# Three maxima over partitions: from one GpSimd instruction each to TensorE transposes and a VectorE row maximum

**Profile.** One profiled execution on the slowest core, in us unless ns is written; L12 is line 12 of the kernel. 1 busy time (PEld: TensorE's weight loads), 2 busy tenths in 40 slices (PEclk: granted clock), 3 DMA queues, 4 the chain that ended last, 5 costly groups with the idle time before them and its releaser, 6 DMA issues.

```text
span 807.7 us, 13657 instructions
## 1 busy us (share of the span) xinstructions
PE 619.7 (77%) x4488; PEld 355.7 (44%) x4488; DVE 636.9 (79%) x1227; ACT 364.1 (45%) x459; POOL 326.4 (40%) x332
## 2 busy tenths in 40 slices
PE   0550057889988998653899999999999169999997
PEld 0540035355554555442455555555545035444443
DVE  0799869588888898887588788788784789999990
ACT  0572157899999998941211211211211133333331
POOL 6845520445656555431311111111110356666631
PEclk9885569899999999985899999999999669999999
DMA  5843561122212222154300000000000001211111
GB/s 150 324 186 154 175 228 40 47 73 69 83 60 81 73 69 75 35 170 150 105 0 1 0 0 0 0 0 0 1 27 1 0 0 54 62 55 52 52 53 66
DMA packets 35827, 55.93 MB, mean 69 GB/s; under 512 B 6240, under 2 KB 20576, under 8 KB 35280
## 3 DMA queue, kind: packets, MB, share of 16 engines
q1 hardware_dynamic: 31648, 37.19, 14.6%
q0 software_dynamic: 4144, 18.29, 6.5%
HBM read 30.94 MB, written 18.22 MB: 61 GB/s over the span
## 4 chain that ended last, share of the span: by engine, by line
DVE 46%; PE 26%; issue 13%; ACT 8%; DMA 2%; POOL 2%; DVEq 1%; SPq 1%; POOLq 0%; ACTq 0%
PE PS L928 19%; DVE H L1372 4%; DVE XG L1661 3%; DVE XG L1662 3%; DVE mixed L1346 2%; DVE XG L1264 2%; ACT H L1094 2%; DVE H L1268 2%; DVE mixed L1697 2%; DVE w_gu L1300 2%; DVE H L1365 1%; POOL w_down L475 1%; DVE H L1279 1%; DVE XG L1268 1%; DVE h_blk L1583 1%
## 5 line engine op out<-in xcount | busy, mean ns | idle before, releaser
L928 PE MATMUL PS<-w_gu,mixed 128*128 128x464 f16 (+1 forms) x1152 | 229.6, 359 | 5.5 <-DVE mixed L1565 4.6
L928 PEld LDWEIGHTS PS<-w_gu,mixed 128*128 128x128 f16 x1152 | 112.2, 98 | 114.8 <-issue 8.2
L980 PE MATMUL PS<-w_down,qa_all 128*128 128x512 f16 (+1 forms) x352 | 105.2, 380 | 0.0
L512 POOL TENSOR_TENSOR H<-H 128x1024 f16<-128x1024 f32 x32 | 76.7, 2398 | 60.4 <-ACT H L1100 57.1
L1346 DVE TENSOR_REDUCE mixed<-PS 128x2 f32<-128x1024 f32 x64 | 77.9, 1217 | 9.6 <-PE PS L747 4.8
L571 POOL TENSOR_TENSOR qa_all<-qa_all,a_blk 128x512 f32<-128x512 f32 x16 | 16.9, 1057 | 155.6 <-DVE qa_all L1486 155.6
L1174 ACT ACTIVATE mixed<-PS,sc 128x464 f32<-128x464 f32 (+1 forms) x48 | 30.6, 638 | 104.7 <-PE PS L928 104.7
L1094 ACT ACTIVATE H<-PS 128x1024 f32<-128x1024 f32 x64 | 65.7, 1027 | 10.8 <-PE PS L772 10.0
L1572 DVE SCALAR_TENSOR_TENSOR H<-PS,sc,mixed 128x464 f32 (+3 forms) x48 | 33.3, 694 | 44.6 <-ACT mixed L1174 44.4
L1100 ACT CAST H<-H 128x1024 f16<-128x1024 f32 x64 | 67.1, 1048 | 1.5
L980 PE MATMUL PS<-w_down,mixed 128*128 128x512 f16 (+1 forms) x176 | 66.9, 380 | 0.0
(11 more groups left out here) (184 smaller groups left out, 1198.2 us busy)
## 6 DMA issues: line engine op xcount, KB each, us to landing
H<-XG SPq DMA_DIRECT2D x192, 32.0 KB, 1.8
wt_scratch<-H SPq DMA_DIRECT2D x10, 512.0 KB, 2.7
H<-in_x SPq DMA_DIRECT2D x16, 256.0 KB, 5.7
qa_all<-in_ctx_in SPq DMA_DIRECT2D x16, 256.0 KB, 2.7
x_scratch<-H SPq DMA_DIRECT2D x16, 256.0 KB, 2.0
xt_scratch<-H SPq DMA_DIRECT2D x16, 256.0 KB, 2.8
xg<-x_scratch SPq DMA_DIRECT2D x16, 256.0 KB, 2.7
out_y<-xg SPq DMA_DIRECT2D x16, 256.0 KB, 2.1
```

The source lines that it names most:

```text
L512: nc.gpsimd.tensor_tensor(p_lo[slot], p32[half], p_hi[slot], ALU.subtract).then_inc(p_lower_ready[half], 1)
L928: last = nc.tensor.matmul(PS[:, 2 * w + slot, 0:w_n], a[u][:, jt * P:(jt + 1) * P], b[:, cc:cc + w_n], start=(k == 0), stop=(k == 3 * NT - 1))
L980: last = nc.tensor.matmul(PS[:, 6 + u, :], a[u][0:r, it * P:(it + 1) * P], b[0:r, it * N:(it + 1) * N], start=(k == 0), stop=(k == 3 * IT ...
```

**Starting point.**

- median of 3 runs: 810.93 us (809.36 to 811.06)
- profiled execution: 809.7 us, span 807.7 us
- VectorE (DVE) busy: 636.9 us, 79% of the span
- TensorE (PE) busy: 619.7 us, 77%
- ScalarE (ACT) busy: 364.1 us, 45%
- GpSimd (POOL) busy: 326.4 us, 40%
- chain that ended last, by engine: DVE 46%, PE 26%, issue 13%, ACT 8%, DMA 2%, POOL 2%

**Task.**

```python
def _quant_act(x2d, reorder_index, select_num):
    g = jnp.maximum(jnp.max(jnp.abs(x2d)) / GSCALE_DIV, 1e-08)
    xr = (x2d / g)[:, reorder_index]
    ...
A, g = _quant_act(x2, ri_in, SELECT)
Wg = _quant_w(w_gate, ri_in, SELECT)
Wu = _quant_w(w_up, ri_in, SELECT)
gate = A @ Wg.T * g
up = A @ Wu.T * g
h = jax.nn.silu(gate) * up
Am, gm = _quant_act(h, ri_mid, SELECT)
Wd = _quant_w(w_down, ri_mid, SELECT)
y = Am @ Wd.T * gm
```

**Patch.** The three `partition_all_reduce` instructions go. In place of each, TensorE transposes the column of row maxima, read 128 times with a zero stride, into PSUM, which puts all 128 values on every partition, and VectorE takes the row maximum of that. For the weights there are two columns, so two transposes and one maximum over 2 x 128. TensorE's waits move too: its transposes of the down weights now stand behind the quantisation of all weights and behind the weights' maxima, and the transpose of the activations' maximum stands ahead of the last two of the 16 tile transposes.

```diff
--- before.py
+++ after.py
@@ -247,6 +247,13 @@
         ln_var = sem("ln_var")
         ln_root = sem("ln_root")
         ln_scales = sem("ln_scales")
+
+        W_TOPS, A_TOPS, H_TOPS = PS[:, 0, 0:2 * P], PS[:, 2, 0:P], PS[:, 6, 0:P]
+
+        def maximum_to_all(dst, rows_max, n, done):
+            for i in range(n):
+                last = nc.tensor.transpose(dst[:, i * P:(i + 1) * P], rows_max[:, i:i + 1].broadcast_to([P, P]), ident[:, :])
+            last.then_inc(done, 1)
 
         block = ctx.enter_context(nc.Block())
         bc = lambda ap, nb: ap.rearrange("p (b o) -> p b o", o=1).broadcast_to([ap.shape[0], nb, BLK])
@@ -496,8 +503,6 @@
             for k, (w, r, b0, nb) in enumerate(w_items):
                 pool.wait_ge(w_scaled, k + 1)
                 nc.gpsimd.tensor_tensor(blk(w), blk(w), bc(wr[0:r, b0:b0 + nb], nb), ALU.mult).then_inc(w_divided, 1)
-            pool.wait_ge(w_max_rows, 1)
-            nc.gpsimd.partition_all_reduce(W_POW, W_MAX, P, RMAX).then_inc(w_max_all, 1)
             pool.wait_ge(gu_stored, 16 * IT)
             for it in range(IT):
                 r = rows(it)
@@ -555,8 +560,6 @@
                                                                       axis=0)).then_inc(x_gathered[half], 16)
 
             gather_half(0)
-            pool.wait_ge(a_max_rows, 1)
-            nc.gpsimd.partition_all_reduce(A_MAX, sc[:, 25:26], P, RMAX).then_inc(a_max_all, 1)
             pool.wait_ge(x1_transposed, TILES)
             xg_v = XG[:, :].rearrange("p (a t) -> p a t", a=NT)
             def copy_out(ii, u):
@@ -610,8 +613,6 @@
                 gate_up_pass(ii, 2)
             gate_up_pass(PAIRS - 2, 1)
             gate_up_pass(PAIRS - 1, 0)
-            pool.wait_ge(h_max_rows, 1)
-            nc.gpsimd.partition_all_reduce(H_MAX, sc[:, 26:27], P, RMAX).then_inc(h_max_all, 1)
 
 
             def over_scale(ii, u):
@@ -686,7 +687,9 @@
                 last.then_inc(gu_transposed, 1)
 
             pe.wait_ge(gu_staged, IT)
-            pe.wait_ge(w_quantised, NT)
+            pe.wait_ge(w_quantised, NT + IT)
+            pe.wait_ge(w_max_rows, 1)
+            maximum_to_all(W_TOPS, W_MAX, 2, w_max_all)
             for it in range(IT):
                 r = rows(it)
                 if it >= 4:
@@ -888,7 +891,11 @@
             out_transpose(PAIRS - 1, 1, PAIRS * 4)
 
 
-            for t in range(6, TILES):
+            for t in range(6, TILES - 2):
+                x1_transpose(t)
+            pe.wait_ge(a_max_rows, 1)
+            maximum_to_all(A_TOPS, sc[:, 25:26], 1, a_max_all)
+            for t in range(TILES - 2, TILES):
                 x1_transpose(t)
 
 
@@ -953,6 +960,9 @@
             for slot in range(2):
                 pe.wait_ge(silu_done[slot], PAIRS * 3)
                 pe.wait_ge(h_ready[slot], PAIRS * 3)
+
+            pe.wait_ge(h_max_rows, 1)
+            maximum_to_all(H_TOPS, sc[:, 26:27], 1, h_max_all)
 
             def h_transpose(ii, u):
                 since(pe, h_rescaled[u], ii + 1)
@@ -1280,6 +1290,7 @@
             wv.step(last)
 
             dve.wait_ge(w_max_all, 1)
+            wv.step(nc.vector.reduce_max(W_POW, W_TOPS.rearrange("p (w c) -> p w c", w=2), AX_X))
             wv.step(ts(W_POW.bitcast(I32), W_POW.bitcast(I32), EXPONENT, None, ALU.bitwise_and))
             wv.step(nc.vector.reciprocal(W_UP, W_POW))
             wv.step(ts(W_DOWN, W_POW, 1.0 / W_TOP, None, ALU.mult))
@@ -1471,6 +1482,7 @@
             dve.wait_ge(x1_max_taken, TILES)
             nc.vector.reduce_max(sc[:, 25:26], a_max[:, :], AX_X).then_inc(a_max_rows, 1)
             dve.wait_ge(a_max_all, 1)
+            wv.step(nc.vector.reduce_max(A_MAX, A_TOPS, AX_X))
 
             wv.step(ts(A_G, A_MAX, 1.0 / (FP8_MAX * 6.0), SCALE_FLOOR, ALU.mult, ALU.max))
             wv.step(nc.vector.reciprocal(A_RG, A_G))
@@ -1632,6 +1644,7 @@
             for u in range(2):
                 dve.wait_ge(tokens_back[u], PAIRS)
             dve.wait_ge(h_max_all, 1)
+            wv.step(nc.vector.reduce_max(H_MAX, H_TOPS, AX_X))
             wv.step(ts(H_G, H_MAX, 1.0 / (FP8_MAX * 6.0), SCALE_FLOOR, ALU.mult, ALU.max))
             wv.step(nc.vector.reciprocal(H_RG, H_G))
             wv.step(ts(H_LIM, H_RG, 1.0 / SCALE_FLOOR, None, ALU.mult))
```

**Estimate beforehand.** The prediction took VectorE or a transfer to set the pace in all three places, with nothing saved; added costs of 0.4 + 0.05 + 0.25 = 0.7 us gave 811.6 us, range 809.2 to 813.4.

**Outcome.** Change in run time: +0.39%.

The changed kernel takes 813.85 us, the median of 20 runs, and the kernel before 810.62 us over 20 runs: a ratio of 1.0039, 95% interval 1.0023 to 1.0056, which is 3.2 us (1.9 to 4.5) slower. The profiled execution of the changed kernel took 816.1 us. Single executions of one kernel differ by 6 to 7 us (810.5 to 816.4 for the changed one, 807.4 to 814.8 for the one before), so the difference of the two profiled spans, 6.4 us, is not the effect; the profile is read stage by stage.

The account below looks back on a forecast made before the run.

Parts of the forecast that it names:

- lay beside the path in all three places: Weights, activations, hidden values: VectorE or a transfer sets the pace, so removing the GpSimd reductions saves nothing.
- 0.25 us for the hidden values: Hidden values' stage: VectorE's new maximum over 128 elements adds about 0.25 us on the path; the transpose hides behind reciprocals.
- strongest way to a slower kernel: Tile loops: shifted VectorE-GpSimd phase, two more stalls of 0.86 us, giving 813.3 us; slower overall had chance 0.20.
- 0.4 us for the row maximum over 256 elements: Weights' stage: VectorE's new maximum over 256 PSUM elements, estimated at 0.4 us on the path.
- TensorE's 18 transposes: Weights' stage: about 0.25 us each, 4.5 us in all, fitting in at least 6.5 us before 101.03.
- VectorE waited for the gathered tokens in either kernel: Activations' stage: scales are ready before the tokens (0.43 us idle before), so neither removed reduction nor new maximum counts.
- The 0.05 us that the prediction allowed for the inserted transpose: Activations' stage: the inserted TensorE transpose may hold the last tile transposes for about 0.05 us.

**Why the prediction was wrong.**

**Main cause.** The kernel got slower by 3.2 us (0.39%), and by the rows of the profile the largest part of it lies at the hidden values' maximum: 2.63 us from the maximum over the tiles to the first rounding (8.43 us against 5.80). Of that, 0.32 us is VectorE's new row maximum, 0.29 us and its start, and 2.31 us is one VectorE operation on one column that took 2.47 us instead of 0.16. It stood still while GpSimd scaled a hidden tile (2.53 us), and ended when GpSimd did. With GpSimd's scaling moved behind VectorE's scale operations, and all else as changed, the operation took 0.16 us, the stretch 6.13 us, and the kernel 2.0 us more than before (0.4 to 3.6). With the hidden values' maximum changed alone, the stretch was 8.43 us and the kernel 2.7 us slower (1.3 to 4.1). With the two other maxima changed and the hidden values' left on GpSimd, the stretch was 5.80 us and the kernel 1.5 us slower (-0.2 to 3.1). From the first rounding to the end the kernels with the held operation took 169.8 and 169.9 us and the kernel before 169.9, so nothing of the 2.63 us is won back there.

**What the removed instruction had done.** In the kernel before, 6.8 us passed between the reduction and GpSimd's next arithmetic, behind a load of a configuration. That delay was on no path that counted; its effect was that GpSimd's scaling began after VectorE's small operations instead of among them. Taking the instruction away took the delay away, and GpSimd began 5.00 us after the maximum over the tiles instead of 7.48. The Trainium skill says in "GPSIMD Engine Reference", 2.1 Instruction dispatch, that the first call to a freshly loaded GpSimd kernel also pays for a load of its code, about 6 us, with no instruction in the profile to show it. The traces agree in size, with 6.75 to 7.25 us of idle time in the four kernels that keep this reduction, but show it on the way back to plain arithmetic, of which that sentence does not speak; on the way in, ahead of the weights' reduction, it was 5.7 to 6.7 us.

**Why VectorE stood still.** The held operation has both inputs in SBUF. With GpSimd's scaling moved, a rounding with one input in PSUM began 1.58 us after the same GpSimd instruction, while that ran, and was not held (1.46 us, as where GpSimd was idle). The Trainium skill says in "SBUF — State Buffer", Who interferes with whom, that a VectorE instruction with two SBUF inputs contends with a GpSimd instruction that reads SBUF. It calls the port pair that they share an exclusive lock, and says, of VectorE's two-port modes, that whoever issues first gets it for the whole instruction while the other fully blocks. The trace agrees: GpSimd began at 640.88 and the held operation 0.08 us later; GpSimd ended at 640.88 + 2.53 = 643.41 and the held operation at 643.43. Two inputs in SBUF are not the only case: in the kernel before, a scale operation on 8 columns with one such input took 1.03 us instead of 0.17 and ended at 379.08, where GpSimd's multiplication of a tile ended at 379.05.

**The step that failed.** The prediction held that the GpSimd reduction lay beside the path in all three places, so that its removal saved nothing and only VectorE's new maxima counted, 0.25 us for the hidden values. The first half was right: no place got faster. The second was not. It priced what the change adds and what it removes, and did not ask when GpSimd would come to its next work. The idle time of 6.70 us before the weights' reduction, waiting for nothing that the profile showed, was in its own rows and could have raised the question. Its strongest way to a slower kernel, a shifted phase between VectorE and GpSimd with a VectorE instruction held beside a GpSimd one, was the right mechanism; it was looked for in the tile loops as two stalls of 0.86 us, and came as one of 2.31 us at the maximum itself. Its reading of those loops was also incomplete: VectorE is held there in every tile, in the first by the operation that it named and in the other 15 by the one before that, so that little hung on the phase. The view of the two lines in the kernel before (durations in ns: least, median, most) shows it:

```profile
...
L1497 DVE TENSOR_TENSOR qa_all<-qa_all,a_blk x16: 166/805/807, 377.9 to 603.1; 128x8 f32<-128x8 f32 x16
...
L1500 DVE TENSOR_SCALAR qa_all<-qa_all x16: 170/171/1030, 378.1 to 604.0; 128x8 f32<-128x8 f32 x16
...
```

In the changed kernel the first of the two is held in all 16 tiles (0.80 to 0.90 us), and the gate and up products took 259.63 us from the gathered tokens to the hidden values' maximum, where they took 259.96 before.

**The weights.** The prediction had 0.4 us for the row maximum over 256 elements; it took 0.42. One more scale operation was held 0.2 us by GpSimd's instruction for a gather, and the stage was 0.60 us longer. TensorE's 18 transposes were done at 95.44 us, long before VectorE needed them at 100.76, as predicted. The gathers began earlier (93.56 instead of 95.11 us), and the trace shows nothing that waited for them.

**The activations.** As predicted, VectorE waited for the gathered tokens in either kernel, and the scales came early for nothing. The margin was small, though: in the kernel before, VectorE waited 3.43 us for the reduction, which started 3.0 us after its input was there, and had its scales at 371.66, only 0.4 us ahead of the tokens. The 0.05 us that the prediction allowed for the inserted transpose are shown by no run.

**What stays open.** The rows give 2.63 + 0.60 + 0 = 3.2 us for the three parts, as much as was measured for all of them. The times of the parts do not add up in this way: the hidden values', the weights' and the activations' part alone took 2.7, 2.5 and 1.6 us more than the kernel before, 6.8 us together, where the rows give 2.6, 0.6 and 0. Two things in the runs account for some of that. First, in each of these three kernels the time is 2.5 us more than the span from the first to the last instruction, in every execution; in the kernel before it is 2.05 and in the changed one 1.94 in the median. So 0.4 to 0.5 us of each loss, 1.4 us of the 6.8, lie outside the span; why is open.

Second, within each kernel the executions with a lower mean granted clock of TensorE are the longer ones: for the changed kernel 0.915 goes with spans of 809.5 to 809.7 us, and 0.904 to 0.908 with 813.1 to 814.4. A straight line with one offset per kernel and chip, through all 130 timed executions whose clock is known, gives an estimate of 4.5 us for 0.01 of the clock. At the same clock, by this estimate, the spans are longer than before by 2.0, 1.4 and 0.3 us for the three parts alone and by 2.5 for all three, each to within 0.7 us. That is close to the rows, but not equal to them. With GpSimd's scaling moved it is 1.5, and with the hidden values' maximum put back on GpSimd 1.8, where the rows give 0.9 and 0.6; so by time the held operation is worth about 1 us, where its rows show 2.3. Whether the changes themselves lower the clock stays open. The sum by rows may therefore agree with the time partly by chance; that the operation was held, and what that cost in its own stretch, does not hang on it.

**What to carry to other kernels.**

When an instruction goes, ask what its engine does next and how much sooner, and which instructions of a shared neighbour will then run beside it: an engine with much idle time can still hold the one on the path. A small operation on a single column is not cheap there: here it waited for nearly the whole of the GpSimd instruction beside it, 2.47 us instead of 0.16. Where GpSimd's work is not needed at once, try to release it behind the last of VectorE's small scale operations, by one wait on a later step: here that took the stretch from 8.43 to 6.13 us.

**What the runs showed of the hardware.**

GpSimd idled 6.75 to 7.25 us between its cross-partition reduction and its next plain arithmetic, behind a configuration load, where the reduction itself took 0.38 us. VectorE's scale operation on two columns was also held by GpSimd's instruction for a gather (0.37 us instead of 0.17, both ending within 0.01 us of each other), but not every one beside such an instruction was: L1294, earlier in the same one, took 0.17 us. The transpose of a column read with a zero stride took 0.29 and 0.32 us of TensorE in two places and 0.44 to 0.48 us in the others, and the row maximum 0.29 us of VectorE for 128 elements from PSUM.
